# A decoder step of retention, attention and routed MLP: where the vector slots of the next stage stand at two hand-overs

## The diff under test

The end of retention's loop (slots 12 to 15) is written out, on all engines. Retention's lead table is changed, the gate of GpSimd moves from the end of one slot to the head of the next, and self attention's vector slot begins with the operations that it ended with, each one slot later. Self attention's lead table has no vector slots of the MLP behind slots 21 and 22, and the MLP's own lead table begins two slots earlier.

```diff
--- before.py
+++ after.py
@@ -99,11 +99,12 @@
         for t in range(begun, phase["peel"]):
             slot(batch_at(t, t % 2))
             lead_in(t)
-        if phase["peel"] < B:
-            with eng.Fori(phase["peel"] // 2, B // 2) as i:
+        unrolled = phase.get("unrolled_from", B)
+        if phase["peel"] < unrolled:
+            with eng.Fori(phase["peel"] // 2, unrolled // 2) as i:
                 slot(batch_at(i * 2, 0))
                 slot(batch_at(i * 2 + 1, 1))
-        for t in range(B, B + phase["skew"][name]):
+        for t in range(unrolled, B + phase["skew"][name]):
             slot(batch_at(t, t % 2))
             lead_in(t)
         if n + 1 < len(phases):
@@ -597,9 +598,9 @@
                 pool.tensor_tensor(rgate[p][:, :], rsg[:, :], gw[:, :], ALU.mult).then_inc(R["gate"].sem, 1)
 
             def slot(at):
+                gate(*at(1))
                 inverse_rms(*at(2))
                 inverse_deviation(*at(3))
-                gate(*at(0))
                 t, _ = at(0)
                 if isinstance(t, int) and t == 5:
                     pool.wait_ge(c_steps, 6)
@@ -1032,6 +1033,14 @@
 
                 def slot(at):
                     if self_attention:
+                        maximum(*at(5), 0)
+                        maximum(*at(5), 1)
+                        maximum(*at(5), 2)
+                        maximum(*at(5), 3)
+                        second_guarded(*at(3))
+                        divided(*at(7))
+                        high_part(*at(5))
+                        low_part(*at(5))
                         residual(*at(7))
                         guarded(*at(2))
                         statistics(*at(0))
@@ -1043,14 +1052,6 @@
                         seeds_times_denominators(*at(6))
                         second_mean_and_variance(*at(2))
                         seeds_times_values(*at(6))
-                        maximum(*at(4), 0)
-                        maximum(*at(4), 1)
-                        maximum(*at(4), 2)
-                        maximum(*at(4), 3)
-                        second_guarded(*at(2))
-                        divided(*at(6))
-                        high_part(*at(4))
-                        low_part(*at(4))
                     else:
                         mean_and_variance(*at(1))
                         normed(*at(2))
@@ -1424,11 +1425,13 @@
         retention = {"tensor": retention_tensor, "scalar": retention_scalar, "vector": retention_vector, "gpsimd": retention_gpsimd,
                      "peel": 6, "skew": skew_of(4)}
         phases = [retention, self_att, mlp1, cross_att, mlp2]
-        retention["lead"] = {"tensor": {2: 1, 3: 1}, "scalar": {2: 1, 3: 1}, "vector": {0: 2, 1: 2}, "gpsimd": {1: 2}}
-        self_att["lead"] = {"tensor": {1: 1, 2: 1, 3: 1}, "scalar": {1: 1, 2: 1}, "vector": dict.fromkeys(range(1, 7), 1),
+        retention["unrolled_from"] = 12
+        retention["lead"] = {"tensor": {1: 1, 2: 1, 3: 1}, "scalar": {1: 2}, "vector": {-4: 1, -3: 1, -2: 1, -1: 1, 0: 1},
+                             "gpsimd": {-2: 1, -1: 1, 0: 1}}
+        self_att["lead"] = {"tensor": {1: 1, 2: 1, 3: 1}, "scalar": {1: 1, 2: 1}, "vector": dict.fromkeys(range(1, 5), 1),
                             "gpsimd": {0: 1, 1: 1, 2: 1, 3: 1}}
         mlp1["lead"] = {"tensor": {0: 1, 2: 1, 3: 1, 4: 1}, "scalar": dict.fromkeys(range(0, 5), 1),
-                        "vector": {-3: 1, -2: 1, -1: 1, 0: 1, 2: 1, 4: 1}, "gpsimd": {-1: 1, 0: 1, 1: 1, 3: 1, 4: 1}}
+                        "vector": {-5: 1, -4: 1, -3: 1, 0: 1, 2: 1, 4: 1}, "gpsimd": {-3: 1, 0: 1, 1: 1, 3: 1, 4: 1}}
         cross_att["lead"] = {"tensor": {1: 1, 2: 1, 3: 1}, "scalar": {1: 1, 2: 1}, "vector": {1: 1, 3: 1, 4: 1, 5: 1, 6: 1},
                              "gpsimd": {0: 1, 1: 1, 2: 1}}
```

## The program it belongs to

```python
# retention, 8 heads
s = einsum('bhqd,bhkd,hqk->bhqk', rope(q) * 16 ** -0.5, rope(k), decay)
o = einsum('bhqk,bhkd->bhqd', s, v)
o = o * rsqrt(mean(o * o, -1) + 1e-5) * g_norm_w
x = layernorm(x + (o.reshape(b, l, 256) * silu(x @ Wg)) @ Wo)
# self attention, 16 heads of 32
x = ln(x, ln1_g, ln1_b)
xn, yn = ln(x, lnx_g, lnx_b), ln(x, lny_g, lny_b)
a = softmax(q @ k.T * 32 ** -0.5) * causal_mask
x_out = x + (a @ v) @ li1_w + li1_b
# MLP
h = gelu(ln(x_out, ln3_g, ln3_b) @ li2_w + li2_b)
x = x + x_out + h @ li3_w + li3_b
```

## The kernel as it stood

| what | value |
|---|---|
| median of 3 runs | 657.42 us (642.81 to 674.48) |
| the profiled execution | 642.35 us, span 640.5 us |
| mean granted TensorE clock | 0.923 |
| busy PE, DVE, ACT, POOL | 82%, 61%, 51%, 40% of the span |

### Profiler output for the unedited kernel

One profiled execution on the slowest core, in us unless ns is written; L12 is line 12 of the kernel. 1 busy time (PEld: TensorE's weight loads), 2 busy tenths in 40 slices (PEclk: granted clock), 3 DMA queues, 4 the chain that ended last, 5 costly groups with the idle time before them and its releaser, 6 DMA issues. The chain is left out here.

```text
span 640.5 us, 19179 instructions
## 1 busy us (share of the span) xinstructions
PE 527.7 (82%) x6214; PEld 385.3 (60%) x6215; DVE 391.4 (61%) x1308; ACT 325.8 (51%) x851; POOL 259.0 (40%) x405
## 2 busy tenths in 40 slices
PE   5888893799999999879789999999979960288881
PEld 1343441677676677578667777777758950166660
DVE  1887887457667666667335766675445751056662
ACT  3555661546656656567435666656637740133330
POOL 1365555234344344467311232222125526325554
PEclk9998997889999999999858999999969975599996
DMA  7300059100000000000000000000000001120000
GB/s 206 102 9 12 12 140 328 48 3 2 3 3 3 0 1 1 2 2 2 2 2 2 3 3 3 2 1 0 2 2 2 2 1 42 54 67 24 19 17 9
DMA packets 18047, 18.18 MB, mean 28 GB/s; under 512 B 5006, under 2 KB 14991, under 8 KB 17819
## 3 DMA queue, kind: packets, MB, share of 16 engines
q1 hardware_dynamic: 16731, 15.20, 8.1%
q0 software_dynamic: 1248, 2.11, 1.0%
HBM read 15.19 MB, written 4.08 MB: 30 GB/s over the span
## 5 line engine op out<-in xcount | busy, mean ns | idle before, releaser
L988 DVE TENSOR_REDUCE mx<-bank 128x4 f32<-128x512 f32 (+1 forms) x128 | 65.9, 578 | 34.2 <-PE bank L706 34.1
L859 ACT ACTIVATE arena<-bank 128x512 f32<-128x512 f32 (+1 forms) x128 | 67.3, 595 | 6.7 <-PE bank L736 6.7
L1090 POOL TENSOR_TENSOR rs<-ve,mhalf 128x1 f32<-128x1 f32 x32 | 22.1, 689 | 97.2 <-DVE ve L968 97.2
L1104 POOL TENSOR_SCALAR_AFFINE_SELECT arena<-arena 128x512 f32<-128x512 f32 x64 | 38.9, 644 | 30.2 <-PE bank L760 22.5
L706 PEld LDWEIGHTS bank<-kT,qT 32*128 32x128 f32 x1024 | 33.0, 193 | 20.7 <-issue 18.3
L716 PEld LDWEIGHTS bank<-qT,kT 32*128 32x128 f32 (+1 forms) x1024 | 30.6, 167 | 20.0 <-DVE mx L988 18.8
L706 PE MATMUL bank<-kT,qT 32*128 32x128 f32 (+1 forms) x1024 | 38.4, 288 | 2.9 <-ACT arena L859 2.7
L716 PE MATMUL bank<-qT,kT 32*128 32x128 f32 (+1 forms) x1024 | 37.5, 284 | 3.9 <-DVE mx L988 3.9
L1022 DVE SCALAR_TENSOR_TENSOR oN<-twice,o 128x512 f32<-128x512 f32 x32 | 22.4, 699 | 29.7 <-PE bank L773 29.5
L760 PEld LDWEIGHTS bank<-arena,vv 128*32 128x32 f32 (+1 forms) x1024 | 29.1, 114 | 16.4 <-issue 11.8
L747 PE MATMUL bank<-arena,ones 128*32 128x512 f32 (+1 forms) x256 | 35.8, 633 | 2.2 <-ACT arena L859 2.2
(11 more groups left out here) (201 smaller groups left out, 1435.0 us busy)
## 6 DMA issues: line engine op xcount, KB each, us to landing
egu<-in_egu SPq DMA_DIRECT2D x1, 2816.0 KB, 12.1
sorted_x<-in_blank_rows SPq DMA_DIRECT2D x1, 1483.5 KB, 8.3
arena<-sorted_x SPq DMA_DIRECT2D x23, 64.5 KB
xT<-in_xT SPq DMA_DIRECT2D x16, 64.0 KB, 2.0
edn<-in_edn SPq DMA_DIRECT2D x2, 512.0 KB, 14.1
a1li<-in_a_li SPq DMA_DIRECT2D x3, 256.0 KB, 2.9
a2li<-in_a_li SPq DMA_DIRECT2D x3, 256.0 KB, 3.8
decay<-in_decay SPq DMA_DIRECT2D x1, 512.0 KB, 4.9
```

The costliest lines, as they stand in the source:

```text
L859: act.activation(E[p][0:TK, g, :], bS[g][0:TK, :], ACT.Exp).then_inc(P["ex"].sem, 1)
L988: dve.tensor_reduce(mx[p][:, g, :], bS[g][:, 0:HG * TK].rearrange("p (h t) -> p h t", h=HG), AX.X, ALU.max, negate=True).then_inc(P["max"] ...
L1090: pool.tensor_tensor(rs2[p][:, :], ve2[p][:, :], mhalf[:, 0:1], ALU.pow).then_inc(P["xp"].sem, 1)
L1104: pool.affine_select(EM[:, g, :].rearrange("p (h s) -> p h s", h=HG), E[p][:, g, :].rearrange("p (h s) -> p h s", h=HG), [[0, HG], [-1, S] ...
```

## A guess before measuring

The prediction took VectorE (17.07 of 20 us) with TensorE (17.52) to bound retention. It summed 642.35 - 5 (first scores) - 1 (cross-attention norms) = 636 us, and said 638, range 623 to 657.

## On the chip

The kernel now needs 0.65% more time.

| | before | after |
|---|---|---|
| median of 42 runs of each, us | 651.24 (638.84 to 675.82) | 654.09 (643.46 to 680.81) |
| ratio after / before | | 1.0065, 95% interval 1.0036 to 1.0095 |
| the profiled execution: time, span, clock | 642.35, 640.5, 0.923 | 653.8, 651.9, 0.898 |

The change made the kernel slower, by 0.65%, some 4 us; 2% or more is excluded in either direction. Single executions of either kernel differ by 37 us, by how long TensorE's clock stays low (in the changed kernel a mean granted clock of 0.918 at 643.8 to 645.3 us, 0.864 at 680.81 us), and the ratio leaves the disturbed ones out; so the two profiled executions, 11.4 us apart, must not be compared end to end.

What follows compares the result with a forecast made beforehand.

Steps and rivals of the forecast that it cites:

- the idle tail: Retention's hand-over to self attention: TensorE stood idle for 5.28 us until 109.59, waiting for the first normed tile.
- slack in VectorE's stream: Retention's slots 12 to 16: slack takes back 2 to 3 us of the inserted norms; loop ends some 5 us later.
- the two 5 us of the tail: Behind retention's loop: the tail loses about 5 us of inserted norms and 5 us of waiting for the first tile.
- scores 5 us earlier: Self attention's start: net of loop and tail, the first scores come about 5 us earlier.
- the way to slower: Retention's end: GpSimd round trips stall VectorE, ScalarE's early slots delay batch 15's copy; 650 us; chance of slower 0.09.
- Its loop term of 8 us: Retention's loop, in the strongest way to slower: the loop loses 8 us while the tail gains nothing.
- Writing the loop out and rotating the slots: Where the change acts: only order at stake, no instruction removed, self attention's vector slot keeps its cyclic order; nothing counted.
- the end of self attention: Last residual about 1 us earlier, the MLP's third and fourth norms later by as much; counted 0.
- Cross attention's norms, begun two slots earlier in the MLP: In the MLP: the earlier cross-attention norms are worth about 1 us.

## Afterwards

### Why the prediction was wrong

**The main cause.** The change is slower because VectorE does five norm slots of self attention, instead of four, ahead of retention's last gated product. The added one is a long one, 2.9 us, and retention's chain paid it in full: the last gated product comes 23.8 us after the output projection of sequence 11, before 20.7. In the changed kernel the first self-attention scores wait for retention's last statistics, so they come later too: 30.4 us after that projection, before 28.5. With TensorE's and ScalarE's order of before and all five norm slots ahead, the gated product stayed at 23.8 and the scores at 30.8; with the fifth norm slot alone then put behind the gated product, they came at 21.1 and 27.7, and the kernel took 0.9955 (0.9914 to 0.9996) of the time before, where the change took 1.0065 (1.0036 to 1.0095). Part of the loss is TensorE's clock behind the scores: up to the first residual the same matmuls took 27.6 us at a granted clock of 0.88, before 26.4 at 0.94, and 24.8 at 1.00 with the fifth slot later. In four traces with five norm slots ahead the clock there was 0.83 to 0.88, in the other four 0.94 to 1.00; that the later hand-over brings the lower clock is not shown beyond that.

**What bounds the hand-over.** The prediction took VectorE and TensorE as retention's bounds, and the idle tail as waiting for the first normed tile (5.28 us of TensorE's idle time). The first is right, the second misread the row. The wait was real, but behind it in TensorE's stream stood sequence 15's transpose, which could not start before VectorE's gated product at 110.77 anyway: it waited another 1.22 us for it, until 111.25. When the tile came 6 us earlier, the scores still waited for retention's statistics of sequence 15 (the last 1.64 us of it for `r_ve` in the changed kernel). In the kernel before, TensorE was busy for the whole 6.2 us from the output projection of sequence 15 to the scores, at a granted clock of 0.53.

**The step that failed.** The prediction let slack in VectorE's stream take back 2 to 3 us of the norms, so that retention's loop would end 5 us later, and let the tail behind it lose 5 us of norms and another 5 us of waiting. No slack took anything back. VectorE 85% busy still was the chain: with a norm slot in each, the three steps between the gated products of sequences 11 and 14 took 7.1 to 7.3 us, before 5.1, 4.5 and 4.7. That is 7.3 us later, not 5. The last step, to the gated product of sequence 15, took 4.3 us instead of 8.6: the tail gave back 4.2 us, not 10. Norm work ahead of the last gated product was 5.6 us before (0.6 in slot 16, 5.0 in slot 17) and 8.5 after (two short slots, then 2.3, 2.85 and 2.9). And the two 5 us of the tail, norms on VectorE and idle time of TensorE, were the same 5 us, seen from two engines and counted twice. Forecast: scores 5 us earlier; measured: 1.9 later. The Trainium skill ("Perfetto Trace Analysis", section "Optimization Strategy") says that where the most-contended engine changes over time, interleaving the regimes may help. The traces here show little of that: from the output projection of sequence 11 to the first self-attention residual the kernel with four spread norm slots took 52.5 us, and the one with four bunched slots and the same self-attention changes 53.0, before 55.0; with five spread slots it was 58.0. So spreading won at most 0.4 us in one trace each, and lost when it put one slot more ahead of the last thing that the next stage waits for.

**ScalarE's and TensorE's early slots.** The prediction named them as the way to slower, with 8 us. They hold back sequence 15's output by 2.6 us (28.0 against 25.4 with their lead of before), but not the first scores (30.4 against 30.8). That rival had the right sign for the kernel and the right engine (a full VectorE), with a size twice too large, 8 us against 4. Its loop term of 8 us was near the 7.3 measured; what it missed is that the tail gave 4.2 back.

**Writing the loop out and rotating the slots**, put down at nothing: right for the first (22.1 us for projection 11 to 15, before 22.3), half right for the second. The rotated vector slot keeps VectorE's own order, but moves the point at which a foreign slot is put in: each slot of the MLP's norms came to stand between a seed product and the maxima or the division that TensorE waits for. Forecast for the end of self attention: 0. Measured: 25.7 us instead of 22.9 from residual 12 to the MLP's first sequence; with only that place put back, 23.2 (both at a clock of 0.93). Some of the 2.8 is this dip of the clock (before 1.00); at a clock of 1.00 the rotated form took 24.1, 1.2 more than before.

**Cross attention's norms, begun two slots earlier in the MLP**, put down at 1 us: 2 us. Every kernel that has this takes 37.9 to 38.0 us from the MLP's first sequence to its fifteenth, every one without it 39.8 to 40.0. Most of it is the clock again: the three without it show a granted clock of 0.96 in the stretch and TensorE busy for 33.8 to 34.0 us, the five with it 0.98 to 1.00 and 32.2 us, for the same matmuls.

**The sum** of the stretches where the change acts is +3.0 + 2.8 - 2.1, +3.8 us before rounding, and the ratio says 4.2. The predicted time of 638 us stood 13 us below the median of before in the same series, 651.24. The change was judged at -6 us, which gave 636, and 638 was put down; the rest came from starting at the profiled run, 642.35, which lies in the lower part of what the kernel before does (638.84 to 675.82). That the measured median, 654.09, still lies in the range of 623 to 657 is owed to its width.

**What stays open.** The self-attention half alone (retention's loop and lead table as before) was measured at 1.0161 and the changed kernel with retention's TensorE and ScalarE lead of before at 1.0225, from six runs each, more than their stretches explain. None of these runs had a mean granted clock above 0.91; at like clock the first is no slower than before (648.61 and 649.56 us at 0.910, against 648.87 at 0.908) and the second, in one pair of runs, neither (652.01 and 652.80 at 0.901). Both traces have a long stretch at a low clock into cross attention, 0.66 and 0.65. So has the kernel in which only retention's loop was written out (0.65), and the kernel with the fifth norm slot later, which has the same self-attention half, has a short one (0.82). That speaks for chance; that the order of the work shifts the odds isn't excluded by these runs. The move of GpSimd's gate was not run by itself; with it, and the norm slots bunched as before, the last gated product came at 21.3 us, before 20.7, so it costs at most 0.6 us.

### What to carry to other kernels

- When work of the next stage is spread over the end of this one, count what stands in the bottleneck's stream ahead of the last result that the next stage waits for. That count sets the hand-over, not where the slots are spread; here one slot more cost 3.1 us at that result, and one slot less won 2.7 back.
- A wait is worth only the distance to what would hold the engine next: look for that before the whole wait goes into a sum, and don't add the same idle time from two engines.
- Rotating a software-pipelined slot leaves its own order alone but moves the point where foreign work goes in. Put that point behind the operation that another engine waits for.
- Compare a stretch in two traces only with its granted clock beside it: here the same matmuls from the first scores to the first residual took 24.8, 26.4 and 27.6 us at 1.00, 0.94 and 0.88.

### What the runs showed of the hardware that was not expected

TensorE's clock is a larger source of spread than the change: the same 669 matmul rows of cross attention's start took 50.1, 63.7 and 71.6 us at 0.83, 0.65 and 0.57. It can stay at half, the 1.2 GHz level, while TensorE is busy without a gap: in the kernel with only the loop written out, the stretch 340 to 360 shows TensorE busy for 20.00 of 20 us at 0.50, and in the changed kernel 19.56 us. The Trainium skill ("TensorE: Matmul & The Clock Gate", section "What's actually happening") has the clock's check run on freely, without regard to a kernel's start, so that one kernel comes out differently from run to run; the traces agree that one stretch of code comes out differently, and show nothing of the check itself. It puts the cost of the clock's ramp at under 1% of a typical kernel's span; here the clock falls again in the middle of the kernel, two executions of the same code differ by 13.6 us in that stretch alone, 2% of 651.1, and the measurement decides.

The clock is also part of what a hand-over costs. In the kernel before, TensorE was idle for 5.28 us ahead of 109.59 and then ran the 6.2 us up to the first scores at a granted clock of 0.53, and dipped once more before the first residual (0.94 over that stretch). Between the kernels here the clock made 1 to 2 us of difference at each of three places: behind the first scores, at the end of self attention, and in the MLP.
